# Hybrid convolution and attention layer: reordered gate stages, early attention weights, a query bias in three bf16 parts, and new orders in the expert stage

**Trace summary.** One profiled execution on the slowest core, in us unless ns is written; L12 is line 12 of the kernel. 1 busy time (PEld: TensorE's weight loads), 2 busy tenths in 40 slices (PEclk: granted clock), 3 DMA queues, 4 the chain that ended last, 5 costly groups with the idle time before them and its releaser, 6 DMA issues.

```text
span 4876.5 us, 70133 instructions
## 1 busy us (share of the span) xinstructions
PE 4270.8 (88%) x22978; PEld 2584.4 (53%) x22984; DVE 3571.9 (73%) x7669; ACT 2699.9 (55%) x3597; POOL 801.6 (16%) x389
## 2 busy tenths in 40 slices
PE   7999999999999999999979967789856777777783
PEld 3555555555555555555548844445424555555563
DVE  6888888888888888888652340434375999999997
ACT  3777777777777777777511122233312655655564
POOL 1222222222222222222210000000010221222122
PEclk9999999999999999999989987999977877877776
DMA  1000000000000000000300000000100000000000
GB/s 44 3 2 2 2 3 2 3 2 3 2 3 2 3 2 3 2 3 2 114 0 1 1 9 0 24 14 14 54 0 20 5 2 4 4 2 4 4 4 5
DMA packets 39953, 45.68 MB, mean 9 GB/s; under 512 B 20152, under 2 KB 29371, under 8 KB 38591
## 3 DMA queue, kind: packets, MB, share of 16 engines
q1 hardware_dynamic: 39152, 43.90, 2.9%
q10 hardware_dynamic: 720, 0.68, 0.0%
HBM read 35.76 MB, written 8.80 MB: 9 GB/s over the span
## 4 chain that ended last, share of the span: by engine, by line
PE 66%; issue 23%; DVE 4%; POOL 3%; ACT 3%; DMA 1%; DVEq 0%; ACTq 0%; SPq 0%; POOLq 0%
PE psum L1696 13%; PE psum L1707 10%; PE psum L1698 10%; PE psum L1697 10%; PE psum L1876 4%; PE psum L1682 3%; POOL late L710 3%; PE psum L1797 2%; PE psum L1796 2%; PE psum L1798 2%; PE psum L1909 2%; PE psum L1853 1%; PE psum L1790 1%; PE psum L1923 1%; PE psum L1939 1%
## 5 line engine op out<-in xcount | busy, mean ns | idle before, releaser
L1186 DVE SCALAR_TENSOR_TENSOR h_parts<-psum,h_parts 128x1024 fp32r<-128x1024 f32 x1024 | 1206.2, 1220 | 338.7 <-ACT h_parts L786 338.7
L786 ACT ACTIVATE h_parts<-psum 128x1024 fp32r<-128x1024 f32 x1024 | 995.0, 1024 | 550.7 <-PE psum L1682 550.6
L1696 PE MATMUL psum<-h_parts,w_parts 128*128 128x512 f32 x2044 | 899.3, 440 | 2.5 <-DVE h_parts L1186 2.5
L1698 PE MATMUL psum<-h_parts,w_parts 128*128 128x512 f32 x2044 | 808.8, 396 | 0.0
L1697 PE MATMUL psum<-h_parts,w_parts 128*128 128x512 f32 x2044 | 800.3, 392 | 0.0
L665 POOL TENSOR_TENSOR arena<-arena 128x1024 bf16<-128x1024 bf16 x256 | 489.2, 1911 | 1831.9 <-PE psum L1682 1180.2
L1193 DVE TENSOR_SCALAR arena<-psum,vec 128x512 f32<-128x512 f32 x1024 | 740.6, 750 | 0.4
L1696 PEld LDWEIGHTS psum<-h_parts,w_parts 128*128 128x128 f32 x2044 | 381.8, 187 | 612.2 <-issue 450.8
L792 ACT ACTIVATE arena<-psum,vec 128x512 f32<-128x512 f32 x1024 | 699.4, 691 | 5.9 <-PE psum L1698 2.7
L1707 PE MATMUL psum<-arena 128*32 128x512 f32 x4096 | 545.5, 605 | 0.9 <-ACT arena L792 0.9
L1698 PEld LDWEIGHTS psum<-h_parts,w_parts 128*128 128x128 f32 x2044 | 383.4, 188 | 89.9
(11 more groups left out here) (294 smaller groups left out, 5577.9 us busy)
## 6 DMA issues: line engine op xcount, KB each, us to landing
arena<-feature_parts SPq DMA_DIRECT2D x512, 2.2 KB
arena<-in_mlp_w SPq DMA_DIRECT2D x2, 4096.0 KB, 13.1
arena<-in_qkv_a SPq DMA_DIRECT2D x8, 768.0 KB, 4.2
arena<-in_x SPq DMA_DIRECT2D x4, 1024.0 KB, 9.9
position_bias<-arena SPq DMA_DIRECT2D x256, 16.0 KB
arena<-position_bias SPq DMA_DIRECT2D x8, 512.0 KB, 4.2
arena<-in_f_q_w SPq DMA_DIRECT2D x1, 4096.0 KB
out_x<-arena SPq DMA_DIRECT2D x16, 256.0 KB, 2.3
```

The costliest lines, as they stand in the source:

```text
L786: nc.scalar.activation(h1[:, g % 2, 0, two, :], ps[:, two, :], ACT.Relu).then_inc(s_hi_done, 1)
L1186: nc.vector.scalar_tensor_tensor(h1[:, g % 2, 1, two, :], ps[:, two, :], 0.0, h1[:, g % 2, 0, two, :].bitcast(F32), ALU.max, ALU.subtract) ...
L1696: mm(z, w1p[:, 0, :], hi, start=True, stop=False)
L1698: mm(z, w1p[:, 1, :], hi, start=False, stop=True).then_inc(s_z2_done, 1)
```

**Old kernel.**

| what | before |
|---|---|
| median of 3 runs | 4878.61 us (4874.37 to 4890.3) |
| profiled execution, its own time | 4878.3 us |
| its span | 4876.5 us |
| TensorE, VectorE, ScalarE busy | 88%, 73%, 55% |
| mean granted clock of TensorE | 0.913 |
| 2800 to 3000 us (gate stages): TensorE, VectorE busy; clock | 135.86, 60.58 us of 200; 0.80 |
| 4000 to 4300 us (expert stage): TensorE, VectorE, ScalarE busy; clock | 233.98, 282.02, 173.51 us of 300; 0.79 |

**Reference program.**

```python
t = _to_tokens(x)
t = t + attn(_ln_t(t)); t = t + ffn(_ln_t(t))

# attn
xn = layernorm(x, ln_in_g, ln_in_b)
Q, K, V = heads(Wq), heads(Wk), heads(Wv)            # 8 heads of 64
out = softmax(where(mask, Q @ K.T * SCALE, -inf)) @ V @ Wo.T
T_logits = tanh(xn @ T_w1.T + T_b1) @ T_w2.T + T_b2
T = softmax(T_logits, axis=1)                        # over the 1024 tokens: the gate
return layernorm(out * T + x0, ln_out_g, ln_out_b)

# ffn: product-key experts
q = (hidden_states @ Wq.T + bq).reshape(b, s, H, QD)     # 2048 queries a token, bias bq
q = layernorm over QD, times ln_g, plus ln_b
s0, s1 = _l2norm(q0) @ _l2norm(keys0).T, _l2norm(q1) @ _l2norm(keys1).T   # 16 x 256 scores
top 16 of each half, their 256 sums, top 16 of those -> fi; w = softmax
inner = hidden . expert_down[fi]; out = sum(gelu(inner) * w * expert_up[fi])
```

**Modification.** The gate stages. TensorE turns the tiles straight from X into four banks in turn, as soon as the perceptron's block is done; ScalarE only copies them to T. The normalised tiles go with one tile of look-ahead; the first eight go ahead of the gate blocks and four more behind the products of each of the first two blocks. The masks and the weights of the first attention unit are loaded at the beginning of the gate stages. The exponential of the gate stands behind the first two projections on ScalarE, and the bf16 identity is made ahead of the gate's softmax.

The expert stage. The query bias is split once into three bf16 parts that stand in three rows, and bf16 products of ones with them begin each accumulation. ScalarE makes the distances of its first one-hot group before it moves the hidden rows, not after. VectorE takes the first four maxima of a tile's scores before it makes the weights and one-hots of the tile before.

```diff
+AHEAD = 4
...
-        BQ = at(0, 2048)
+        BQ = at(0, 1024, BF16)
+        ONES16 = at(8032, P // 2, BF16)
+        QBR = [at(43904 + a, C * 4 // P) for a in (0, 16)]
+        QBP = at(43936, 24, BF16).rearrange("p (r j) -> p r j", r=3)
...
             sp.dma_start(TW1, A["T_w1"].rearrange("(k p) o -> p k o", p=P)).then_inc(s_c_in, 16)
+            sp.dma_start(QBR[0], A["f_q_b"].rearrange("(p j) -> p j", p=P)).then_inc(s_w0_stored, 16)
+            sp.dma_start(WA.rearrange("p w k o -> p (w k o)"), A["qkv_a"][0]).then_inc(s_wa_in, 16)
+            for w, (hp, hh) in enumerate(((1, 0), (1, 1), (2, 0))):
+                sp.dma_start(MASK[:, w, :], A["masks"][hp, :, hh * STRIP + PIX - P - 256:hh * STRIP + PIX + 256]).then_inc(s_mask_in, 16)
...
             sp.dma_start(TW, by_tile(TD2), allow_slow_non_contiguous=True).then_inc(s_tw_in, 16)
 
-            for w, (hp, hh) in enumerate(((1, 0), (1, 1), (2, 0))):
-                sp.dma_start(MASK[:, w, :], A["masks"][hp, :, hh * STRIP + PIX - P - 256:hh * STRIP + PIX + 256]).then_inc(s_mask_in, 16)
-            for u in range(UNITS):
-                if u:
-                    sp.wait_ge(s_pr_mm, 3 * u)
+            for u in range(1, UNITS):
+                sp.wait_ge(s_pr_mm, 3 * u)
                 sp.dma_start(WA.rearrange("p w k o -> p (w k o)"), A["qkv_a"][u % PAIRS]).then_inc(s_wa_in, 16)
...
+            sp.wait_ge(s_idb_ready, 2)
+            sp.dma_start(BQD.rearrange("r (p j) -> p r j", p=P), QBP).then_inc(s_f_stored, 16)
...
-            sp.wait_ge(s_bq_zero, 2)
-            sp.dma_start(BQ[0:1, :], A["f_q_b"].partition_broadcast(1)).then_inc(s_d_in, 16)
+            sp.wait_ge(s_bq_zero, 3)
+            sp.wait_ge(s_f_stored, 112)
+            sp.dma_start(BQ[0:3, :], BQD).then_inc(s_d_in, 16)
...
+            nc.gpsimd.memset(ONES16, 1.0).then_inc(s_bq_zero, 1)
...
-            act.wait_ge(s_x2_done, 16 + 1)
-            def stage(i, k):
-                nc.scalar.copy(XS[:, k], X[:, :, bass.ds(i * P, P)]).then_inc(s_xs_ready, 1)
-
-            def move(it, last=False):
-                for k in range(2):
-                    i = it * 2 + k
-                    act.wait_ge(s_ts_mm, i + 1)
-                    nc.scalar.copy(T[:, bass.ds(i, 1), :].rearrange("p a c -> p (a c)"), ps[:, k, :]).then_inc(s_tt_done, 1)
-                    if not last:
-                        stage(i + 2, k)
-
-            stage(0, 0)
-            stage(1, 1)
-            with act.Fori(0, TILES // 2 - 1) as it:
-                move(it)
-            move(TILES // 2 - 1, last=True)
-            with act.Fori(0, TILES // 2) as it:
-                for k in range(2):
-                    i = it * 2 + k
-                    act.wait_ge(s_xt2_mm, i + 1 + 1)
-                    for c in range(CC):
-                        nc.scalar.activation(XNT[:, c, bass.ds(i * P, P)], ps[:, 2 + k, c * P:(c + 1) * P], ACT.Identity,
-                                             bias=v("in_b")[:, c:c + 1], scale=v("in_g")[:, c:c + 1]).then_inc(s_xnt_done, 1)
-
-            with act.Fori(0, NBLK) as k:
-                act.wait_ge(s_tl_mm, k + 1)
+            for i in range(TILES):
+                act.wait_ge(s_ts_mm, i + 1)
+                nc.scalar.copy(T[:, i, :], ps[:, i % 4, :]).then_inc(s_tt_done, 1)
+
+            def normalised_turned(i):
+
+                act.wait_ge(s_xt2_mm, i + 1 + 1)
+                for c in range(CC):
+                    nc.scalar.activation(XNT[:, c, i * P:(i + 1) * P], ps[:, i % 2, c * P:(c + 1) * P], ACT.Identity,
+                                         bias=v("in_b")[:, c:c + 1], scale=v("in_g")[:, c:c + 1]).then_inc(s_xnt_done, 1)
+
+            for i in range(8):
+                normalised_turned(i)
+            for k in range(NBLK):
                 for o in range(CC):
                     act.wait_ge(s_th_mm, k * CC + (o + 1))
                     nc.scalar.activation(TH[:, o, :], ps[:, 2 + o, :], ACT.Tanh, bias=v("T_b1")[:, o:o + 1]).then_inc(s_th_out, 1)
+                for i in range(4 * k + 8, min(4 * k + 12, TILES)):
+                    normalised_turned(i)
                 act.wait_ge(s_tl_mm, k + 1 + 1)
-                nc.scalar.copy(TL[:, bass.ds(k * 4, 4)], ps[:, 6, 0:4]).then_inc(s_tl_done, 1)
-            act.wait_ge(s_trs_done, 1)
-            nc.scalar.activation(TRE[0:BATCH, :], TR[0:BATCH, :], ACT.Exp, accum_out=sc[0:BATCH, 65:66]).then_inc(s_tre_done, 1)
+                nc.scalar.copy(TL[:, 4 * k:4 * k + 4], ps[:, 6, 0:4]).then_inc(s_tl_done, 1)
...
-            act.wait_ge(s_trs_done, 1)
-            nc.scalar.activation(TRE[0:BATCH, :], TR[0:BATCH, :], ACT.Exp, accum_out=sc[0:BATCH, 65:66]).then_inc(s_tre_done, 1)
...
             projected(0, 0)
             projected(0, 1)
+            act.wait_ge(s_trs_done, 1)
+            nc.scalar.activation(TRE[0:BATCH, :], TR[0:BATCH, :], ACT.Exp, accum_out=sc[0:BATCH, 65:66]).then_inc(s_tre_done, 1)
...
+            def distances(i):
+
+                act.wait_ge(s_picka, i + 1)
+                for t in range(TG):
+                    a = TG * DVE_GROUPS + t
+                    ins = nc.scalar.activation(OHA[0][:, t, :], IOTA, ACT.Abs, scale=-1.0, bias=PICKA[:, a:a + 1])
+                ins.then_inc(s_abs_done, 1)
+
             def one_hot(i):
 
-                act.wait_ge(s_picka, i + 1)
                 for g in range(ACT_GROUPS):
-                    if g == 0:
-                        for t in range(TG):
-                            a = TG * DVE_GROUPS + t
-                            ins = nc.scalar.activation(OHA[g][:, t, :], IOTA, ACT.Abs, scale=-1.0, bias=PICKA[:, a:a + 1])
-                    else:
+                    if g:
                         act.wait_ge(s_apart_done, i * (ACT_GROUPS - 1) + g)
-                        ins = nc.scalar.activation(OHA[g], OHA[g], ACT.Abs)
-                    ins.then_inc(s_abs_done, 1)
+                        nc.scalar.activation(OHA[g], OHA[g], ACT.Abs).then_inc(s_abs_done, 1)
                     act.wait_ge(s_abs_done, i * ACT_GROUPS + (g + 1))
...
                     stage_row(i - 1)
+                    distances(i - 1)
                 if not last:
                     act.wait_ge(s_in_mm, i + 1)
...
+            nc.vector.tensor_copy(IDB, ident[:, :]).then_inc(s_idb_ready, 1)
             dve.wait_ge(s_tr_in, 16)
...
-            nc.vector.tensor_copy(IDB, ident[:, :]).then_inc(s_idb_ready, 1)
+            dve.wait_ge(s_w0_stored, 64)
+            step(nc.vector.tensor_copy(QBP[:, 0], QBR[0]))
+            step(nc.vector.tensor_tensor(QBR[1], QBR[0], QBP[:, 0], ALU.subtract))
+            step(nc.vector.tensor_copy(QBP[:, 1], QBR[1]))
+            step(nc.vector.tensor_tensor(QBR[0], QBR[1], QBP[:, 1], ALU.subtract))
+            nc.vector.tensor_copy(QBP[:, 2], QBR[0]).then_inc(s_idb_ready, 1)
...
-            def best(n, values, src, places, before=None, between=None):
+            def best(n, values, src, places, before=None, between=None, made=0):
 
                 for k in range(0, TOPK, 8):
                     if k and before:
                         before()
-                    for j in range(n):
+                    for j in range(0 if k else made, n):
...
+                values = lambda j, k: VI[:, j // 2, 0, TOPK * (j % 2) + k:TOPK * (j % 2) + k + 8]
                 if not first:
+                    dve.wait_ge(s_sc_out, i * 2 + 1)
+                    step(nc.vector.tensor_copy(sc[:, 93:94], v("one")))
+                    for j in range(AHEAD):
+                        nc.vector.max(values(j, 0), SC[:, j, :])
                     weights_and_one_hots(i - 1)
                 dve.wait_ge(s_sc_out, i * 2 + 2)
...
-                best(H8, lambda j, k: VI[:, j // 2, 0, TOPK * (j % 2) + k:TOPK * (j % 2) + k + 8], lambda j: SC[:, j, :],
-                     lambda j, k: IX[:, TOPK * j + k:TOPK * j + k + 8], before=others)
+                best(H8, values, lambda j: SC[:, j, :],
+                     lambda j, k: IX[:, TOPK * j + k:TOPK * j + k + 8], before=others, made=0 if first else AHEAD)
...
-            with pe.Fori(0, TILES // 2) as it:
-                for k in range(2):
-                    pe.wait_ge(s_xs_ready, it * 2 + (k + 1))
-                    for c in range(CC):
-                        ins = nc.tensor.transpose(ps[:, k, c * P:(c + 1) * P], XS[:, k, c, :], ident[:, :])
-                    ins.then_inc(s_ts_mm, 1)
-            with pe.Fori(0, TILES // 2) as it:
-                for k in range(2):
-                    pe.wait_ge(s_xh_ready, it * 2 + (k + 1))
-                    pe.wait_ge(s_xnt_done, it * (2 * CC) + 1)
-                    for c in range(CC):
-                        ins = nc.tensor.transpose(ps[:, 2 + k, c * P:(c + 1) * P], XH2[:, k, c * P:(c + 1) * P], ident[:, :])
-                    ins.then_inc(s_xt2_mm, 1)
-
+            for i in range(TILES):
+                pe.wait_ge(s_x2_done, CC * (i // 4 + 1) + 1)
+                if i >= 4:
```

(30 more changed lines are left out.)

**Estimate beforehand.** No engine was full in the gate stretch, handing tile pairs around; VectorE limited the expert stage. Savings of 46.5 and 36 us, 82 us, were taken as 80 us: 4798 us, range 4780 to 4828.

**Outcome.**

| | before | after |
|---|---|---|
| median | 4879.41 us (4874.37 to 4890.3, 4 runs) | 4799.34 us (4799.02 to 4803.16, 4 runs) |
| profiled execution, its own time | 4878.3 us | 4803.16 us |
| its span | 4876.5 us | 4801.4 us |
| mean granted clock | 0.913 | 0.913 |

The account below looks back on a forecast made before the run.

Parts of the forecast that it names:

- the gate stretch: From the perceptron's end to the first attention scores: no engine is full, and 5.5 + 14 + 27 = 46.5 us would be saved.
- the expert stage: VectorE is the limit there and waits 2.9 us a turn; 2.6 us a turn saved over 14 turns, 36 us.
- The early weights: After the gate logits: TensorE stood 27.7 us for queued weights; loaded early, projections start at once, saving 27 us.
- a little late to the first maxima: At the first attention scores: VectorE comes perhaps 2 us late, which the third projection covers.
- The turned tiles: VectorE's 5.64 us wait for first statistics: transposes straight from x and one copy a tile remove about 5.5 us.
- The normalised tiles: Before the first gate block: sixteen tiles took 33.8 us; two in flight and eight moved into blocks save 14 us.
- the interleaving: Eight of the sixteen normalised tiles go inside two gate blocks, costing about 4 us in each.
- the second term: Expert stage: four maxima of 0.4 us fill VectorE's wait for turned picks, 9.6 us in ten turns.
- The first term: Expert stage: bf16 bias products take some 3 us less of 4.2 us a turn, so the sums start earlier.
- The other side: Expert-stage clock falls below 0.78, chains stretch a tenth, about 7 us of new waits a turn: 4900 us; slower 0.02.

**Why the prediction was right, and where it was not.**

The prediction said 4798 us from two terms, 46.5 us for the gate stretch and 36 us for the expert stage, rounded down to 80. The kernel took 4799.34 us, 80 us less than before. The mechanism was right for the gate stretch and half right for the expert stage. Both terms came out smaller in the traces, 44.3 us and 30.4 us, and one reason behind each did not hold. The main cause of the outcome are the first attention weights, loaded early (27.4 us), and next to them the shorter bias products in bf16 (25 to 30 us).

**The early weights, forecast 27 us, measured 27.4 us: right.** Before, TensorE had nothing to do for 27.4 us after the gate's logits, because the first attention weights stood on the DMA queue behind the gate's softmax through memory, although they do not depend on it. After, its first projection begins 0.06 us behind the logits. With the loads of the masks and weights put back behind the round trip, and the gate's exponential ahead of the projections again, as that order needs, the changed kernel took 4827.39 us instead of 4799.34 us. Beside the bf16 bias this is the largest cause of the result. That VectorE would come a little late to the first maxima and that this would be covered was right too: it began them 2.3 us after TensorE had finished those scores (3040.35 against 3038.1 us), and the values of the first unit were still 45.2 us earlier, as the projection had been.

The largest single part of that wait is one store. In the kernel before, the 8 KB of logits took 10.9 us from issue to landing:

```profile
gate_logits<-arena SPq DMA_DIRECT2D x1, 8.0 KB, 10.9
```

The Trainium skill, "DMA: Bandwidth & Descriptors", in "Rules for kernel authors", says that a transfer whose last dimension is not contiguous becomes one descriptor for each element; the trace agrees: between 3030 and 3070 us, with this store and the load back into the tiles' order, each of 2048 elements, 4196 of 4712 packets were under 512 bytes.

**The turned tiles, forecast 5.5 us, measured 5.7 us: right.** VectorE waited 5.64 us for the first four tiles, staged and copied in turn by ScalarE, and after the change it began its statistics with no wait. This is read from the two traces; no run undid it by itself.

**The normalised tiles, forecast 14 us, measured 11.2 us: the pace was right, the interleaving was mis-sized.** With two tiles in flight the first eight took 11.3 us on TensorE (2912.54 to 2923.82 us), where 11.6 us had been forecast from ScalarE's 2.9 us a pair. The other eight were to cost 4 us inside each of two gate blocks. They cost 5.8 and 5.9 us: the blocks took 25.65 and 25.97 us against 19.9 and 20.1 us before. That is 11.6 us, about what they cost ahead of the blocks, and 34.1 - 11.3 - 11.6 = 11.2 us is the gain. A kernel that turned all sixteen ahead of the blocks took 106.1 us for the stretch, against 106.3 us. The forecast priced the four tiles of a block alone: they took 4.7 and 4.3 us and filled 0.8 us of a wait for ScalarE. What it left out is that the products around them took longer, the logits by 3.1 and 1.2 us and the second block's large products by 1.3 us. The stretches of the first two blocks after the change, by the table of windows on core 0 (columns: busy us of PE, PEld, DVE, ACT, POOL, then the granted clock):

```profile
2939.00:2950.00 11.00, 8.83 (x43) 8.47 (x42) 2.00 (x4) 5.74 (x17) 0.00 (x0) 0.63 0.00 0
2950.00:2967.00 17.00, 17.00 (x39) 7.41 (x38) 0.00 (x0) 2.53 (x4) 0.00 (x0) 0.84 0.00 0
2967.00:2976.00 9.00, 6.83 (x45) 6.33 (x44) 1.14 (x3) 5.98 (x18) 0.00 (x0) 0.82 0.02 4
...
2992.00:2996.00 4.00, 3.79 (x33) 3.79 (x34) 0.00 (x0) 0.18 (x2) 0.00 (x0) 1.00 0.00 0
...
3012.00:3018.00 6.00, 5.74 (x32) 5.68 (x32) 0.00 (x0) 0.21 (x1) 0.00 (x0) 0.64 0.01 3
```

The clock was granted at 0.63 where the turned tiles and the logits' small products follow one another with gaps, and the same 32 products took 6.83 us there that take 3.73 us at 1.00. The gaps are not shown to be the cause: in the last block the clock was at 0.64 and the products took 5.77 us right behind 15.7 us of dense products, with no turned tile near. In four other traces with the same gate code these last products took 3.73 us. The two levels behind such means, 1.2 and 2.4 GHz, are those that the Trainium skill names in "TensorE: Matmul & The Clock Gate", "What's actually happening"; the 0.50 of 2919 to 2953 us before and the 1.00 of 2992 to 2996 us after show them both.

**The expert stage, forecast 2.6 us a turn, measured 2.0 us: the bias was the right mechanism, the second term did not exist.** The prediction read two waits of VectorE, 1.95 us a turn for the first sums and 1.07 us for the turned picks, gave the first to the shorter bias and the second to the four maxima taken ahead, and added them. They are two parts of one excess. A chain of TensorE and ScalarE runs from the picks over the turned picks, the inner products, the hidden rows and the queries to the first sums: 27.7 us behind the picks before, 25.7 us after. VectorE's own work between the same two points is the same in whatever order it is done, so work moved into the first wait lengthens the second. The runs show it directly. With the maxima ahead and the bias in float32, VectorE waited 0 us for the picks, 0.35 us in front of the added copy and 2.7 us a turn for the sums, in turns of 70.6 us (70.3 before). With the bf16 bias and the maxima in their old place it waited 0.8 us for the picks and 0.14 us for the sums, in turns of 68.3 us, the same as with all. And with the bf16 bias as the stage's only change the kernel took 4803.66 us, 1172.0 us of it from the first query on, against 1171.3 us with all three changes and 1201.6 us before. So the shorter bias products alone are the stage's gain. Its size is 29.6 us against the trace of before, and 25.5 us against a kernel with the old expert stage behind the changed gate stretch (1197.5 us). That kernel and the kernel before run the same expert stage, so these times are good to about 4 us. Neither the maxima ahead nor ScalarE's earlier distances bring anything that can be measured.

The first term was mis-sized as well: the forecast took some 3 us a turn off the four bias products, and they lost 2.6 us. Why 2.0 us a turn and not those 2.6 us: the trace of the changed kernel has the inner products at 6.2 us, 0.55 us longer than before, and the first of them starts 0.1 us later. The clock over these turns is granted at 0.77, against 0.78 before and 0.79 with the maxima in their old place, where the inner products took 5.5 us. There VectorE's own work was the limit, so that a chain shorter by another 0.9 us brought nothing. That the clock made the inner products longer is a guess and was not tried. In two other traces of the same expert stage they took 5.8 us, at means of 0.77 and 0.78, and the turns had a mean of 68.1 us, so that 2.2 us were saved there.

The Trainium skill, "FP8 and Floating Point Precision", "TensorE Precision Notes", says that a true float32 product is four passes through the array. The trace agrees in the ratio: five float32 products a bank at 4.29 us are 0.86 us each, and 3.65 us with the bf16 bias leave 0.22 us for that one, about a quarter.

**The other side**, a granted clock that falls further in the expert stage and stretches its chains to 4900 us, did not come: it went from 0.78 to 0.77.

**The total was closer than its parts, and that was luck.** The traces give 44.3 + 30.4 = 74.7 us. With 1.0 us of the untouched perceptron, less 0.5 us lost before the expert stage, that is 75.1 us, by the slowest of the four runs. The median of those is 4 us below it, and the median of the kernel before 1 us above its profiled run, which made up for what the two terms lacked.

**What to carry to other kernels.**

Two waits of one engine in one turn may only be added when they end different chains: follow both releasers back, and if the second is fed by the first, price the chain's length less the engine's own work, once. To test it, shorten the chain and move the work in separate kernels. Before a difference of a few us is given a cause, compare two traces of the same code in the same stage: here they differed by 4 us. And look at what stands behind a slow round trip on an in-order queue: the loads that do not depend on it are the cheapest 27 us in this kernel.

**What the hardware showed that was not expected.**

The same small products cost up to twice as much from one place to the next: 32 products of one column took 6.83 us after a stretch of single transposes (granted clock 0.63) and 3.73 us behind 15.7 us of dense products (1.00). But behind just such dense products, in the last block, they took 5.77 us (0.64) in this trace and 3.73 us in four other traces of the same gate code. What stands in front of them does not settle it, and 2 us of this stretch come and go between runs of one code. And turns of the same instructions settle at different lengths. With the expert stage of the changed kernel they took 68.27 us with a sums wait of 0.5 us, but in the run with all sixteen tiles first they began at 67.95 us with a sums wait of 0.14 us and drifted to 68.27 us; before the change they went round between 69.5 and 71.1 us. Differences of 0.3 us a turn are inside that.
